# Cross-attention softmax: the two key halves of the exponentials are added on GpSimd before the row-sum matmuls

**Profiler page.** How to read it: one execution, slowest core, us unless ns; L and a number is a source line. 1 busy time by engine, 2 the same in 40 slices (tenths; PEclk the granted TensorE clock), 3 DMA queues, 4 the chain that set the end, 5 groups by cost and what they waited for, 6 DMA issues and landing times.

```text
span 1525.1 us, 25466 instructions
## 1 busy us (share of the span) xinstructions
PE 1398.2 (92%) x8594; PEld 1098.4 (72%) x8594; DVE 1235.3 (81%) x2029; ACT 766.3 (50%) x1710; POOL 670.1 (44%) x749
## 2 busy tenths in 40 slices
PE   5899999999999999999999999879999998359985
PEld 4788888888888888888888888766777776213331
DVE  6988888888888888888887888636899888769996
ACT  4444444545445444455555455444444444048884
POOL 4434335234334334333443433342345443448984
PEclk9999999999999999999999999989999999779999
DMA  5401101011011110021113011230000004014433
GB/s 208 166 2 42 52 19 42 28 42 42 28 42 35 34 42 15 15 69 56 36 46 101 14 62 35 77 111 15 15 15 15 14 1 173 1 25 96 87 85 94
DMA packets 73379, 79.92 MB, mean 52 GB/s; under 512 B 46006, under 2 KB 46518, under 8 KB 72892
## 3 DMA queue, kind: packets, MB, share of 16 engines
q1 hardware_dynamic: 73276, 78.73, 17.0%
HBM read 59.83 MB, written 8.40 MB: 45 GB/s over the span
## 4 chain that ended last, share of the span: by engine, by line
PE 49%; DVE 30%; issue 10%; POOL 7%; ACT 2%; DMA 1%; DVEq 1%; SPq 0%; POOLq 0%; ACTq 0%
PE psum L326 9%; PE psum L328 8%; PE psum L327 8%; DVE rope_b L513 6%; PE psum L934 4%; PE psum L936 3%; PE psum L935 3%; DVE total_e L526 3%; DVE p L522 3%; PE psum L367 3%; DVE acc L556 2%; DVE s L494 2%; PE psum L388 2%; DVE rope_a L513 2%; PE psum L1002 2%
## 5 line engine op out<-in xcount | busy, mean ns | idle before, releaser
L730 POOL TENSOR_TENSOR qk<-rope_a,rope_b 128x512 f32<-128x512 f32 x128 | 177.4, 1386 | 569.9 <-DVE rope_b L513 569.9
L326 PE MATMUL psum<-x_hi,w_hi 128*128 128x512 f32 x512 | 212.0, 414 | 11.4 <-POOL w_lo L724 11.4
L328 PE MATMUL psum<-x_hi,w_lo 128*128 128x512 f32 x512 | 202.4, 395 | 0.0
L327 PE MATMUL psum<-x_lo,w_hi 128*128 128x512 f32 x512 | 201.1, 393 | 0.0
L513 DVE SCALAR_TENSOR_TENSOR rope_b<-psum,qk_bias,sin 64x512 f32<-64x512 f32 x256 | 192.0, 750 | 3.7
L604 ACT ACTIVATE e<-s 128x384 f32<-128x384 f32 x128 | 66.4, 519 | 243.2 <-DVE s L494 243.2
L494 DVE SCALAR_TENSOR_TENSOR s<-psum,tri 128x384 f32<-128x384 f32 x128 | 70.7, 553 | 121.5 <-PE psum L367 121.5
L326 PE MATMUL psum<-w_hi,x_hi 128*128 128x256 f32 x512 | 147.4, 288 | 0.0
L327 PE MATMUL psum<-w_lo,x_hi 128*128 128x256 f32 x512 | 144.7, 283 | 0.0
L328 PE MATMUL psum<-w_hi,x_lo 128*128 128x256 f32 x512 | 144.6, 282 | 0.0
L618 ACT ACTIVATE e<-p 128x128 f32<-128x128 f32 x128 | 39.3, 307 | 184.0 <-DVE p L522 184.0
(11 more groups left out here) (178 smaller groups left out, 3774.4 us busy)
## 6 DMA issues: line engine op xcount, KB each, us to landing
stage<-w_self_dram SPq DMA_DIRECT2D x64, 256.0 KB, 3.0
w_raw<-w_ffn_dram SPq DMA_DIRECT2D x32, 512.0 KB, 3.7
acc<-xT_dram SPq DMA_DIRECT2D x4, 1024.0 KB, 7.6
acc<-x_dram SPq DMA_DIRECT2D x1, 4096.0 KB, 14.4
w_signs<-w_sign SPq DMA_DIRECT2D x16, 256.0 KB, 2.1
c_raw<-ctxT_dram SPq DMA_DIRECT2D x8, 512.0 KB, 3.5
xstage<-w_cross_dram SPq DMA_DIRECT2D x16, 256.0 KB, 3.0
w<-w_signs SPq DMA_DIRECT2D x2, 2048.0 KB, 12.1
```

The lines of the kernel that those rows point to most:

```text
L326: pe.matmul(ps, ah, bh, start=n == 0, stop=False)
L327: pe.matmul(ps, ah, bl, start=False, stop=False)
L328: last = pe.matmul(ps, al, bh, start=False, stop=n == len(pairs) - 1)
L730: nc.gpsimd.tensor_tensor(qk[:, k % 2, which, :], rope_a[:, which, :], rope_b[:, which, :], ALU.add).then_inc(qk_ready, 1)
```

**Starting point.**

| | before |
|---|---|
| median of 3 runs | 1526.98 us (1524.52 to 1528.63) |
| profiled execution, its own time | 1528.63 us |
| span of the profile | 1525.1 us |
| busy over the span: PE, DVE, ACT, POOL | 92%, 81%, 50%, 44% |
| granted TensorE clock, mean | 0.972 |
| first clip to last clip of the cross-attention | 1021.8 to 1302.0 us |

**Task.**

```python
q = proj(hs, Wq, bq, S); k = proj(at, Wk, bk, T); v = proj(at, Wv, bv, T)   # 16 heads of 32
scores = jnp.clip(jnp.einsum('bhsd,bhtd->bhst', q, k) / math.sqrt(HD), -50.0, 50.0)
scores = jnp.where(attend, scores, -10000.0)
scores = jnp.clip(scores, -50.0, 50.0)
probs = jax.nn.softmax(scores, axis=-1)
probs = probs / (probs.sum(axis=-1, keepdims=True) + 1e-08)
ctx = jnp.einsum('bhst,bhtd->bhsd', probs, v)
```

**Patch.** For each chunk GpSimd adds the two key halves of `e` into a new tile `e_sum`; the matmuls by ones then read `e_sum`, one for each head instead of two. GpSimd waits for both exponentials of the chunk and for the mix of the chunk before (the reader of `e_sum`); TensorE waits for the sum behind its value matmuls. In GpSimd's list the addition stands ahead of `split_o` of the slot.

```diff
+        e_sum = sb("e_sum", [P, HEADS_IN, S])
...
+        e_summed = sem("e_summed")
...
-                for kt in range(HALVES):
-                    for h in range(HEADS_IN):
-                        last = pe.matmul(psA[h * H:(h + 1) * H, S:2 * S], ones[:],
-                                         e[:, c % 2, h, kt * S:(kt + 1) * S], start=kt == 0, stop=kt == 1,
-                                         tile_position=(0, h * H))
+                pe.wait_ge(e_summed, b * CH + c + 1)
+                for h in range(HEADS_IN):
+                    last = pe.matmul(psA[h * H:(h + 1) * H, S:2 * S], ones[:], e_sum[:, h, :], start=True, stop=True,
+                                     tile_position=(0, h * H))
                 last.then_inc(av_mm, 1)
...
+            def sum_e(b, c):
+                pool.wait_ge(e_ready, (b * CH + c + 1) * HALVES)
+                wait(pool, av_mm, b * CH + c)
+                nc.gpsimd.tensor_tensor(e_sum[:], e[:, c % 2, :, 0:S], e[:, c % 2, :, S:2 * S], ALU.add
+                                        ).then_inc(e_summed, 1)
...
+                    if live(b):
+                        sum_e(b, i)
                     pb, pc = before(b, i)
                     if live(pb):
                         split_o(pb, par if i else 1 - par, pc)
```

**Estimate beforehand.** From batch 2 on, GpSimd's order was to delay VectorE's gapless chain: +7 us over batches 2 to 6, about +1 in the last, about -1 in batches 0 and 1, in sum +7: 1533.5 us, range 1522 to 1541.

**Outcome.** Slower: a run takes 1.4% more time than it did.

The changed kernel takes 1547.07 us (median of 4 runs, 1545.1 to 1550.83) against 1525.97 us for the kernel before, measured beside it. The ratio is 1.0139, with a 95% interval of 1.0114 to 1.0165: 1.4% slower.

A forecast was written before the change was run, and what follows sets the result against it.

The forecast's parts named there:

- The delay through GpSimd's list: Cross-attention, batches 2 to 6: additions delay output step and root, so x1 norm comes 1.3 to 1.5 us later each, +7.
- the stretch after the x1 norm: From x1 norm to the next batch's first clip: VectorE has no gap that could give the delay back.
- The last batch: End of the cross-attention: the later output step delays take_y, adding about 1 us.
- Batches 0 and 1: First two cross-attention batches, which have no output step: they give back about 1 us.
- TensorE's saving: Half the matmuls by ones dropped: 17 us of TensorE time, about 0.54 per chunk; shorter mixes only become waiting after x1 norm.
- The way to the other side: VectorE catches up, TensorE stays the limit, about 0.5 us kept in most chunks: near 1516 us; faster by over 0.3%: 0.16.

The follow-up runs named there:

- matmuls put back: Changed kernel with the eight matmuls by ones over the two key halves back as before, GpSimd's addition kept but its result unread: 1551.29 us.
- additions of chunks 0 and 1 narrowed: Changed kernel with GpSimd's addition cut to one element for each head in chunks 0 and 1 only: 1529.57 us.
- all narrowed: Changed kernel with GpSimd's addition cut to one element for each head in every chunk, waits and halved matmuls kept: 1521.29 us.
- those of chunks 2 and 3 narrowed: Changed kernel with GpSimd's addition cut to one element for each head in chunks 2 and 3 only: 1539.34 us.

**Why the prediction had the direction right and the size wrong.**

The prediction was 1533.5 us, with a range up to 1541 and a sum of +7 us (on 1526.98 us, the time then known, that makes 1534.0). Measured were 1547.1 us, 21 us slower than the 1526.0 of the kernel before. The main cause of the slowdown is the 76 us of additions put on GpSimd, 2.38 us for each of 32 chunks: with all of them cut to almost nothing and all else kept, the kernel took 1521.3 us. They cost 25.8 us, and the shorter mixes on TensorE give back only about 4. They cost it in two ways: GpSimd's later work comes late, and VectorE's scalings and copies between SBUF tiles that start beside a GpSimd operation end only behind it.

- **The delay through GpSimd's list was right in mechanism, and its size partly by luck.** It was forecast that the output step, the addition of chunk 1 and the split would push the root of the x1 norm back (the layer norm of the next batch's input, ahead of its query projection), and that the x1 norm would come 1.3 to 1.5 us later in each of batches 2 to 6. The trace shows a wait of 1.40 us for the root, and from first clip to x1 norm those batches grew by 6.6 us in sum (93.0 to 99.6). But batch 2 grew by only 0.5 us, the others by 1.4 to 1.6, and in each of those GpSimd's output step had waited 0.36 us for VectorE's y norm. It did so because the scaling of two values ahead of that norm ended only behind the addition, 2.08 us instead of 0.22, which was not in the forecast.
- **The step that failed is the stretch after the x1 norm.** The prediction said that VectorE has no gap there that could give anything back, and then took its length as unchanged. It grew by 8.7 us in sum over the same batches (90.6 to 99.3). VectorE's operations themselves got longer: in batch 3 the x2 norm (the layer norm of a finished batch) in that stretch went from 1.00 us for two to 1.79, the copy of four mask values from 0.97 to 1.49, since a GpSimd operation runs beside them and they end only behind it. Over the five batches the x2 norms make 6.45 us of the growth and the mask copies 2.15. The x2 norm is held by the addition and by the split behind it, the copy by the split of the context, an old operation that now runs later. With the additions of chunks 2 and 3 cut to almost nothing the x2 norm took 1.00 us again, the stretch came back to 91.9 us in sum, and the kernel took 1539.3 us, 7.7 less. A sign of it stood in the trace before: the copy of four values took 0.97 us there and ended at 1164.40, 0.03 us after GpSimd's split of the context (1164.37).
- **The last batch was sized at 1 us and cost 4.1.** Apart from the late output step, TensorE waited 4.8 us once for the addition of chunk 1, and the output projection stands behind that in its list, so VectorE's next step waited 2.5 us for TensorE.
- **Batches 0 and 1 were right:** -1 forecast, -1.2 measured.
- **TensorE's saving was sized at 17 us of busy time; the records show 13.7** (34.4 to 20.7), and about 4 of it reach the end: 1521.3 against 1525.4 us with the additions nearly free. The prediction was right that it would mostly turn into waiting. The way to the other side that it named, TensorE as the limit and 1516 us, was out of reach even without the additions, since VectorE's stretch after the x1 norm stays at 90.3 us in sum, whatever TensorE saves.
- **The feed-forward took 3.0 us more in the profiled run** (187.8 against 184.8), which the prediction did not have. Its work is unchanged. In its first 20 us the granted clock was 0.64 instead of 0.75. The profiles of all eight kernels line up with that clock: 184.6 to 184.8 us at 0.74 or 0.75 (before, matmuls put back, additions of chunks 0 and 1 narrowed), 185.6 and 185.8 at 0.69 and 0.70 (all narrowed, those of chunks 2 and 3 narrowed), and 186.7 to 187.8 at 0.63 or 0.64 (changed, four pieces, addition behind the root). So these 3 us go with the clock. A longer last batch alone does not bring the low clock: it took 67.2 us in the changed kernel and 67.6 with the matmuls put back, where the clock was 0.74. Why the clock fell was not tested.

Not every hold costs what it lasts. The scaling of two values was held most of all (1.8 to 10.8 us over the run), but it stands in the first half of a batch, where GpSimd's chain ends last, and only the 0.36 us that GpSimd waited behind it reached that chain. With each addition cut into four instructions its holds nearly vanished (2.6 us) and VectorE was busy 13.6 us less, yet the kernel took 1546.1 us: GpSimd's additions were longer by 0.4 to 0.8 us each, and the mask copy was still held to the end of the context split (1.50 us). The hold of the x1 norm, which does stand on the path, costs about what it lasts: with the addition of chunk 1 moved behind the root, the wait of 1.4 us went away, the x1 norms grew from 7.0 to 15.2 us over the run, and the kernel took 1549.0 us.

By the Trainium skill, page "SBUF — State Buffer", section "Who interferes with whom", this is one shared port pair that is taken for a whole instruction. The traces agree: a scaling of two values that started 0.41 us into an addition of 2.40 us ended 0.03 us after it.

**What to carry to other kernels.**

Work moved to GpSimd has two prices that its own duration in a free slot does not show: everything behind it in GpSimd's list moves, and VectorE's scalings and copies between SBUF tiles that start while it, or one of the operations it moved, runs are held to the end of that operation. Before moving work there, follow the list to the next result that another engine waits for, and lay the new operation's time, and the new times of those behind it, over VectorE's rows on the path. Price the saved engine by its slack too: 13.7 us off TensorE were worth 4 where VectorE was nearly as full.

**What the runs showed of the hardware.**

- A VectorE scaling of 128x2 values took 0.22 us alone and up to 2.31 us under a GpSimd addition of 2.39 us. VectorE's operations that read PSUM (clips 1.21 us, reciprocals 1.75 us) and the statistics of SBUF tiles (0.69 us) kept their times beside it.
- GpSimd's f32 addition took 2.38 us for 1,024 elements per partition, 2.8 to 3.2 us as four instructions of 256, and 0.21 us for 4.
- It goes the other way too: before, GpSimd's split of 128x256 values that started inside VectorE's x2 norm took 0.99 us, and the norm kept its 1.00 us. With no such operation of VectorE beside it the split took 0.73.
